# A two-layer graph kernel: matmul order in the load by a table, group 1's sums in other banks, reordered copies, the last tile in 128 columns

### What does this kernel compute?

```python
def layer(h, w_self, w_neigh):
    return relu(h @ w_self.T + (A @ h) @ w_neigh.T)

A  = adj.astype(float32)
x1 = layernorm(x + (x + A @ x))
h1 = layer(x1, w_self_0, w_neigh_0)
out = layernorm(x1 + layer(h1, w_self_1, w_neigh_1))
```

### What was edited?

The order of the pieces in the load moves: the turn stands behind chunk 1 instead of 2, the product with the neighbour weights behind chunk 2 instead of 4, the split at chunk 3 instead of 5, the product with the self weights behind chunk 4 instead of 6. The held blocks are placed by a table, with the same 28 blocks in the load and 12 behind it. Row group 1 sums in banks 6 and 7. The second layer's copies for the late groups stand ahead of the next group's sum and relu. The last tile of pass 3 is multiplied in 128 columns, so that both f16 parts add up in one place of PSUM, and its two scales lie in two banks, with a signal between them. Two looks move ahead of the last split, others behind the copies, and the loads of three small weights move from the first queue to ScalarE's.

```diff
-C_STATS, C_STD, C_NORM, C_TURN, C_COPY, C_SMALL, C_SPLIT, C_SELF, C_COPY_RT = 0, 1, 1, 2, 3, 4, 5, 6, 7
-HELD_CHUNKS = {1: {6: 1}, 2: {0: 1, 3: 1, 6: 2}, 3: {0: 2, 3: 1, 6: 1, 7: 1}, 4: {0: 2, 3: 1, 6: 1, 7: 1},
-               5: {0: 2, 3: 1, 6: 1, 7: 1}, 6: {0: 2, 3: 1, 6: 1, 7: 1}, 7: {0: 2, 3: 1, 6: 1}}
+C_STATS, C_STD, C_NORM, C_TURN, C_COPY, C_SMALL, C_SPLIT, C_SELF, C_COPY_RT = 0, 1, 1, 1, 2, 2, 3, 4, 7
+HELD_AT = {
+    (1, 5): ((0, 0),), (1, 6): ((1, 0),),
+    (2, 1): ((2, 0),), (2, 4): ((0, 1),), (2, 5): ((1, 1),),
+    (3, 0): ((2, 1),), (3, 1): ((3, 0),), (3, 2): ((3, 1),), (3, 5): ((0, 2),), (3, 6): ((1, 2),),
+    (4, 0): ((2, 2), (3, 2)), (4, 1): ((4, 0),), (4, 4): ((4, 1),), (4, 5): ((0, 3),), (4, 6): ((1, 3),),
+    (5, 0): ((2, 3), (3, 3)), (5, 1): ((4, 2),), (5, 4): ((4, 3),), (5, 6): ((0, 4),),
+    (6, 0): ((1, 4), (2, 4)), (6, 1): ((3, 4),), (6, 4): ((4, 4),),
+    (7, 0): ((1, 5), (2, 5)), (7, 4): ((4, 5),),
+}
-LOOKS_BEFORE = {0: 1, 4: 5, 5: 4}
+LOOKS_AFTER = {4: 3, 5: 4}
...
-        sums1 = ps[:, 0:2, :].rearrange("p b (t c) -> p (b t) c", t=2)
+        def sums1(s):
+            bank = 6 if s == 1 else 0
+            return ps[:, bank:bank + 2, :].rearrange("p b (t c) -> p (b t) c", t=2)
...
-            sp.dma_start(wn0t_sb[:], wn0_t).then_inc(w_in, 16)
-            sp.dma_start(ws0t_sb[:], ws0_t).then_inc(w_in, 16)
-            sp.dma_start(w1t_sb[:], w1_t).then_inc(w_in, 16)
...
+                    if n == CHUNKS - 1:
+                        act.dma_start(wn0t_sb[:], wn0_t).then_inc(w_in, 16)
+                        act.dma_start(ws0t_sb[:], ws0_t).then_inc(w_in, 16)
+                        act.dma_start(w1t_sb[:], w1_t).then_inc(w_in, 16)
...
-            for g in range(1, LAST):
+            for g in range(1, HELD):
                 relu_h1(g)
                 copy_g1(g - 1)
+            for g in range(HELD, LAST):
+                copy_g1(g - 1)
+                relu_h1(g)
...
-                elif c == 0:
-                    pe.wait_ge(pass1_read, s)
+                elif c == 0 and s > 1:
+                    pe.wait_ge(pass1_read, 1 if s == 2 else s)
...
-            for b in ready[:third]:
+            for b in ready[:4]:
                 pass2_block(*b)
             turn_x1(GROUPS - 1)
-            for b in ready[third:2 * third]:
+            for b in ready[4:6]:
                 pass2_block(*b)
             neighbour_product0(GROUPS - 1)
-            for b in ready[2 * third:]:
+            for b in ready[6:]:
...
+            def last_part(sources, bank):
+
+                t = TILES - 1
+                for j in sources:
+                    for half in range(2):
+                        mm = pe.matmul(ps[:, bank, 0:D], a8[:, t // GT, j, (t % GT) * P:(t % GT + 1) * P],
+                                       g1parts[:, j, half * D:(half + 1) * D], start=(j == sources[0] and half == 0),
+                                       stop=(j == sources[-1] and half == 1))
+                return mm
...
+            pe.wait_ge(pass3_read, TILES - 4)
+            last_part(most, P3_BANKS[(TILES - 1) % 4]).then_inc(last_most, 1)
+            pe.wait_ge(g1_copied, GROUPS)
+            last_part(rest, MA).then_inc(pass3_done, 1)
...
+            for _ in range(2):
+                look()
             split_g0_lo(GROUPS - 1)
...
             sum_h1(0)
-            for g in range(LAST):
-                for _ in range(LOOKS_BEFORE.get(g, 0)):
+            look()
+            for g in range(HELD - 1):
+                sum_h1(g + 1)
+                copy_u(g)
+                peak_g1(g, peaks[:, g:g + 1])
+            for g in range(HELD - 1, LAST):
+                copy_u(g)
+                ins = peak_g1(g, peaks[:, g:g + 1])
+                for _ in range(LOOKS_AFTER.get(g, 0)):
                     look()
                 if g + 1 < LAST:
                     sum_h1(g + 1)
-                copy_u(g)
-                ins = peak_g1(g, peaks[:, g:g + 1])
...
+                        if t == TILES - 1 and step in (0, 2):
+
+                            if step == 2:
+                                dve.wait_ge(pass3_done, TILES)
+                            col = 2 + step // 2
+                            done_a = after(nc.vector.scalar_tensor_tensor(r, ps[:, MA if step else bank, 0:D],
+                                                                          inv[:, col:col + 1], r, ALU.mult, ALU.add))
+                        elif t == TILES - 1 and step in (1, 3):
+                            pass
```

More of the change, by code:

```diff
@@ L80, in held_schedule @@
 def held_schedule():
[L83 to L93, removed]
+    done = [b for blocks in HELD_AT.values() for b in blocks]
+    for (s, c), blocks in HELD_AT.items():
+        for g, j in blocks:
+            assert g < HELD and (g < s or (g == s and j < c)) and (j < s - 1 or (j == s - 1 and c > C_SPLIT))
+    assert len(done) == len(set(done))
+    return HELD_AT, [(g, j) for j in range(GROUPS) for g in range(HELD) if (g, j) not in done]
 def graph_layers(nc, x, adj_t, wn0, wn0_t, ws0_t, w1_t, x1_dram, out):
@@ L209, in graph_layers @@
         pass3_read = sem("pass3_read")
+        last_most = sem("last_most")
         var3_ready = sem("var3_ready")
@@ L332, in cast @@
                 if n == LAST * CHUNKS:
+                    act.wait_ge(cast_act, NARROW_AT)
                     act.wait_ge(cast_dve, NARROW_AT)
@@ L464, in pass1_chunk @@
                     pe.wait_ge(x_lo, c + 1)
-                elif c == 0:
-                    pe.wait_ge(pass1_read, s)
+                elif c == 0 and s > 1:
+                    pe.wait_ge(pass1_read, 1 if s == 2 else s)
                 for j in range(c * GT, (c + 1) * GT):
                     for t in range(GT):
-                        mm = pe.matmul(sums1[:, t, :], a8[:, s, j, t * P:(t + 1) * P], xparts[:, j, :],
+                        mm = pe.matmul(sums1(s)[:, t, :], a8[:, s, j, t * P:(t + 1) * P], xparts[:, j, :],
                                        start=(j == 0 and t % 2 == 0), stop=(j == TILES - 1), skip_group_check=True)
@@ L539, in _ @@
             ready = [b for b in held_rest if b[1] < GROUPS - 1]
-            third = -(-len(ready) // 3)
-            for b in ready[:third]:
+            for b in ready[:4]:
                 pass2_block(*b)
             turn_x1(GROUPS - 1)
-            for b in ready[third:2 * third]:
+            for b in ready[4:6]:
                 pass2_block(*b)
             neighbour_product0(GROUPS - 1)
-            for b in ready[2 * third:]:
+            for b in ready[6:]:
                 pass2_block(*b)
@@ L591, in _ @@
                 pass3_part(t, rest, 1).then_inc(pass3_done, 1)
-            for t in range(4, TILES):
+            def last_part(sources, bank):
[6 more added lines that the diff above has]
+                return mm
+            for t in range(4, TILES - 1):
                 pe.wait_ge(pass3_read, t - 3)
@@ L675, in cast @@
                     dve.wait_ge(cast_act, NARROW_AT)
+                    dve.wait_ge(cast_dve, NARROW_AT)
                 nc.vector.tensor_copy(a8[:, g, c * GT + ACT_TILES:(c + 1) * GT, :],
@@ L690, in norm_stats @@
                 dve.wait_ge(pass1_done, s + 1)
-                link(nc.vector.scalar_tensor_tensor(r, r, two_sx, sums1[:, :, 0:D], ALU.mult, ALU.add))
-                nc.vector.tensor_tensor(r, r, sums1[:, :, D:2 * D], ALU.add).then_inc(pass1_read, 1)
+                link(nc.vector.scalar_tensor_tensor(r, r, two_sx, sums1(s)[:, :, 0:D], ALU.mult, ALU.add))
+                nc.vector.tensor_tensor(r, r, sums1(s)[:, :, D:2 * D], ALU.add).then_inc(pass1_read, 1)
                 dve.wait_ge(pass1_read, s + 1)
@@ L840, in _ @@
                         if step == 0:
-                            dve.wait_ge(pass3_done, t + 1)
+                            if t == TILES - 1:
+                                dve.wait_ge(last_most, 1)
+                            else:
+                                dve.wait_ge(pass3_done, t + 1)
                             dve.wait_ge(u_copied, t // GT + 1)
-                        if step < 4:
+                        if t == TILES - 1 and step in (0, 2):
[6 more added lines that the diff above has]
+                            pass
+                        elif step < 4:
                             col = 2 + step // 2
```

### What does the profiler show before the change?

How to read it: one execution, slowest core, us unless ns; L and a number is a source line. 1 busy time by engine, 2 the same in 40 slices (tenths; PEclk the granted TensorE clock), 3 DMA queues, 4 the chain that set the end, 5 groups by cost and what they waited for, 6 DMA issues and landing times.

```text
span 401.2 us, 7103 instructions
## 1 busy us (share of the span) xinstructions
PE 374.1 (93%) x2808; PEld 280.1 (70%) x2808; DVE 236.4 (59%) x688; ACT 112.7 (28%) x165; POOL 0.9 (0%) x8
## 2 busy tenths in 40 slices
PE   0696999999999999999999999999999999999993
PEld 0384867667686776857744764455988888888882
DVE  4756353272613526134243588836359999999986
ACT  3654543443433424433401311014101000000010
POOL 0000000000000000000000000000000000000000
PEclk9998999999999999999999999999999999999998
DMA  7999999999899797957400000002030000000000
GB/s 294 421 416 418 421 424 415 427 396 396 319 407 380 288 393 289 373 202 289 168 26 0 2 2 0 0 2 65 41 105 29 2 28 26 29 2 26 29 34 22
DMA packets 13424, 76.28 MB, mean 190 GB/s; under 512 B 1488, under 2 KB 2512, under 8 KB 4944
## 3 DMA queue, kind: packets, MB, share of 16 engines
q1 hardware_dynamic: 12096, 73.67, 46.4%
q10 hardware_dynamic: 1296, 2.16, 1.4%
HBM read 71.63 MB, written 4.19 MB: 189 GB/s over the span
## 4 chain that ended last, share of the span: by engine, by line
PE 84%; DMA 7%; DVE 6%; SPq 1%; ACT 1%; issue 1%; DVEq 0%
PE ps L575 28%; PE ps L506 25%; PE ps L470 23%; DMA a<-in_adj_t 7%; PE ps L523 4%; PE ps L490 2%; PE ps L497 2%; PE ps L481 1%; DVE rows L719 1%; DVE a L676 1%; DVE rows L691 1%; DVE rows L692 1%; DVE rows L846 1%; DVE stats L695 1%; SPq L257 0%
## 5 line engine op out<-in xcount | busy, mean ns | idle before, releaser
L470 PE MATMUL ps<-xparts,a 128*128 128x256 f16 x1024 | 122.6, 278 | 8.2 <-ACT a L334 3.8
L470 PEld LDWEIGHTS ps<-xparts,a 128*128 128x128 fp8e4 x1024 | 101.3, 100 | 31.1 <-issue 8.2
L506 PE MATMUL ps<-a,gparts 128*128 128x512 fp8e4 x512 | 116.2, 379 | 0.0
L575 PE MATMUL ps<-stage,a 128*128 128x256 f16 x1024 | 112.6, 273 | 0.3 <-DVE rows L846 0.3
L575 PEld LDWEIGHTS ps<-stage,a 128*128 128x128 fp8e4 x1024 | 100.1, 98 | 12.3 <-DVE rows L846 0.6
L506 PEld LDWEIGHTS ps<-a,gparts 128*128 128x128 f16 x512 | 49.8, 98 | 55.9 <-issue 2.9
L846 DVE SCALAR_TENSOR_TENSOR rows<-ps,inv,rows 128x128 f32<-128x128 f32 x128 | 44.5, 347 | 6.2 <-PE ps L575 6.1
L334 ACT ACTIVATE a<-stage 128x1024 fp8e4<-128x1024 int32 x42 | 43.3, 1049 | 16.7 <-DMA stage<-in_adj_t 16.6
L676 DVE CAST a<-stage 128x1024 fp8e4<-128x1024 int32 x42 | 27.9, 685 | 17.2 <-DMA stage<-in_adj_t 17.1
L431 ACT ACTIVATE std<-mv,cols 128x1 f32<-128x1 f32 x32 | 9.4, 295 | 98.7 <-DVE mv L859 98.7
L726 DVE SCALAR_TENSOR_TENSOR gparts<-ps,scale,gparts 128x512 f16<-128x512 f32 x8 | 6.0, 751 | 48.9 <-ACT gparts L355 48.9
(11 more groups left out here) (67 smaller groups left out, 203.4 us busy)
## 6 DMA issues: line engine op xcount, KB each, us to landing
stage<-in_adj_t SPq DMA_DIRECT2D x42, 1024.0 KB, 8.7
a<-in_adj_t SPq DMA_DIRECT2D x22, 1024.0 KB, 9.8
rows<-in_x SPq DMA_DIRECT2D x4, 512.0 KB, 5.7
x_dram<-rows ACTq DMA_DIRECT2D x8, 256.0 KB, 6.8
xparts<-x_dram SPq DMA_DIRECT2D x2, 1024.0 KB, 4.9
out<-rows SPq DMA_DIRECT2D x7, 256.0 KB, 2.0
out<-rows SPq DMA_DIRECT2D x4, 64.0 KB, 1.6
w1t_sb<-in_w_t SPq DMA_DIRECT2D x1, 128.0 KB, 15.9
```

The lines of the kernel that those rows point to most:

```text
L470: mm = pe.matmul(sums1[:, t, :], a8[:, s, j, t * P:(t + 1) * P], xparts[:, j, :], start=(j == 0 and t % 2 == 0), stop=(j == TILES - 1), sk ...
L506: mm = pe.matmul(ps[:, acc_bank(g), :], gparts[:, j, part * D:(part + 1) * D], a8[:, g, j, :], start=(first and j == jg * GT and part == 0 ...
L575: mm = pe.matmul(ps[:, P3_BANKS[t % 4], part * 2 * D:(part + 1) * 2 * D], a8[:, t // GT, j, (t % GT) * P:(t % GT + 1) * P], g1parts[:, j, ...
```

### What were the times without the change?

| | |
|---|---|
| median of 3 runs | 402.85 us |
| the profiled execution | 402.96 us |
| its span in the trace | 401.2 us |
| TensorE (PE) busy | 374.1 us, 93% |
| VectorE (DVE) busy | 236.4 us, 59% |
| ScalarE (ACT) busy | 112.7 us, 28% |
| granted TensorE clock over the span | 0.993 |
| L575 weight load, 128 x 128 fp8 | 98 ns |
| L668 look, 128 x 2048 uint32 | 2290 ns, 14 times |

### What was expected?

TensorE was taken to bound the kernel, its amount of work unchanged. Gains of 2.0 (start of load), 0.7 (casts), 0.6 (copies) and 0.2 (tail) sum to 3.5 us off 402.85, so 399.4 us, range 397.4 to 401.7.

### What happened to the run time?

Change in run time: -0.52%.

The changed kernel took 400.27 us (median of 6 runs, 399.94 to 400.63) against 402.47 us before (median of 6, 401.96 to 402.94): ratio 0.9948, 95% interval 0.9938 to 0.9959. It is 2.2 us faster; 3.5 were forecast.

A forecast was written before the change was run, and what follows sets the result against it.

The forecast's parts named there:

- the start of the load: Load up to row group 2: idle banks and earlier turn, products and splits remove TensorE idle time, taken as 2.0 us.
- The one more held block: Load, ahead of row group 2: earlier turn, products and splits make one more held block fit, about 1.73 us.
- The idle banks: Load, chunk 8: its sums no longer wait for VectorE to empty two banks, which gives back 1.16 us.
- a lowered clock: Load, behind chunk 8's wait: 48 matmuls took 7.07 us, not 5.2; 1.8 us went to this or to arrivals.
- The casts: Later in the load: held blocks stand in front of both waits for VectorE's casts; 0.7 of 1.2 us is gained.
- The late copies: Second layer's late products: copies ahead of the next sum remove two waits of 0.3 us, 0.6 us in all.
- The tail: Last tile of pass 3 and VectorE's steps behind it: net gain 0.2 us.
- its term for TensorE: Last tile: 64 matmuls of 128 columns replace 32 of 256; 3.5 us both ways or 6.3, 1.0 us loss taken.
- VectorE's side: Tail: of 1.6 us from TensorE's end to the fourth partial sum's end, 1.2 go with one step left behind.
- The way to a slower kernel: Last tile's loads cost 2.8 us; turn at chunk 1 stalls seven groups 0.5 us each; 404.3 us, chance of slower 0.06.

### Why was the prediction partly right?

**The direction was right.** TensorE's work is one stream, and behind the load the gain is the idle time taken out of it. 2.2 us came, 3.5 were forecast. The main cause of the outcome: most of the gain comes from two places behind the load, and the start of the load, the largest term of the forecast, brought nothing, because there TensorE waits for operands that come no sooner. With only group 1's sums moved to idle banks the kernel took 402.41 us against 402.40, and a weight transfer moved in the same change cost 1.0 us: the changed kernel with the three weight loads put back on the first queue took 399.26 us against 400.27. With only the late copies and looks changed the kernel took 401.44 us against 402.32; with only the last tile, 401.71; with only the load part, 402.22. These are 0.9, 0.6 and 0.1 us, 1.6 together; the 0.6 left to the 2.2 is within the intervals of single runs, about 0.4 us either way each.

**The step that failed is the start of the load: 2.0 us were forecast there and nothing came.** The sum priced the order of the work and left out when its operands would be there.

- The size of it. Up to chunk 16, the first of row group 2, both kernels have done the same work. TensorE started that chunk at 57.49 us in the profiled execution of before, which was a long one, at 56.89 in the kernel with only the late copies and looks changed, whose load is that of before, and at about 57.07 in the changed kernel. So the start of the load gained 0.4 us on the long execution and lost 0.2 on the other. The one more held block that was forecast ahead of group 2 isn't there: two stand ahead of it in both kernels.
- The move of three small weight loads to ScalarE's queue was given no price. Issued behind the cast of chunk 7, the last landed at 42.26 us. The first small product of before began at 46.96 us, later than that; the new order wanted it at 41.3 us (the end of the chunk that began at 39.42, with 1.91 us). TensorE stood 1.06 us, on the chain that ended last. The product needed only the first of the three, which had landed at 36.1 us (issued at 29.0, 7.1 us to land), but it waited for a semaphore that all three count up. Chunk 11 was cast by 41.97 us, so no late arrival filled the gap. With the weights back the last chunk was done at 199.43 us instead of 200.27.
- The idle banks were to give 1.16 us. They gave none: with them alone the kernel took 402.41 us against 402.40. Chunk 8 started at 33.47 us, but the waits for chunks 9 and 10 grew to 1.70 and 0.99 us. With the idle pair given to group 2 instead, so that chunk 8 waits again, the time was 399.47 against 399.26 us. Two of those six runs took 400.94 and 401.3 us, so the banks may give something in executions in which chunk 8 is late; that is not shown.
- The wait of 3.22 us for VectorE that this rested on was from one of the longer executions. With only the late copies and looks changed, the same load waited 1.67 us. In both, VectorE empties the banks only behind its cast of chunk 8, so the later that chunk, the longer the wait: the cast began at 33.84 us and the emptying at 34.45, or at 32.70 and 33.30. The forecast named a lowered clock as one reading of the 7.07 us behind the wait. The profile bears that out for that execution: behind the pause of 3.22 us the granted clock was 0.50 from 37 to 40 us, the lower of the two levels of 1.2 and 2.4 GHz, and 48 such matmuls took 5.40 us at the full one. Behind the pause of 1.67 us it stayed at 1.00, so there the loss of 1.7 us doesn't exist and can't be given back.

**The casts came as forecast, net.** 0.7 us was forecast. From the start of chunk 16 to the end of the last chunk 143.79 us passed before, 143.77 with only the late copies and looks changed, and 143.20 in the changed kernel, 0.6 less. The two cast waits of 0.6 us went, but the split, moved ahead of the cast of a group's fifth chunk, made new ones. VectorE's cast of chunk 12 began at 44.95 us, behind a split that had waited 2.68 us for ScalarE and began at 44.28, and TensorE stood 0.51 us at 45.77 and again at 93.24 us. The Trainium skill, TensorE: Matmul & The Clock Gate, section Architectural detail: the array is 16× 32×32, not 1× 128×128, says that ScalarE and VectorE are strict in their order; the trace agrees, as that cast stands behind the split it doesn't need.

**Two small terms were not in the sum.** The held blocks behind the load, put ahead of the last small products as 4, 2 and 1, gave 0.3 us: the lead grew from 1.01 us at the last chunk to 1.30 at 237.38 us, and with only the load part changed from 0.90 to 1.19, while with only the late copies and looks changed this stretch took 37.40 us, as before. The end of the program took 0.3 back: 2.7 us passed from VectorE's last instruction to the end of the span, before 2.4, and 2.4 again with the weights back on the first queue.

**The late copies were right and too small.** 0.6 us was forecast from the waits listed, 0.9 came. The listed waits of 0.31 us are counted from the modelled end of a matmul group: from start to start, 48 matmuls and the wait took 10.83 us before and 10.36 after, 0.47 us less, and the second place gave as much (14.29 and 13.81 us).

**The tail was right in sign, and wrong in its term for TensorE.** A loss of 1.0 us was charged in case the weight load set the pace at its 98 ns. It doesn't: 56 matmuls of 128 columns, each with a load of 98 ns, took 3.14 us, 56 ns each, so the loads overlap, and 64 of them cost about 0.1 us more than 32 of 256 columns at 109 ns. VectorE's side was forecast at 1.2 us; its last instruction began 0.7 us sooner, as steps for the tile before stand in its queue between the first and the second partial sum (392.26 and 392.44 us) and ahead of the relu. Alone, the tail is worth 0.6 us (401.71 us); forecast was 0.2. The Trainium skill, TensorE: Matmul & The Clock Gate, section Back-to-back issue gap, gives about 81 ns for a load and a matmul of 128 columns in a stream, and N/2.4 + 2.5 ns, by which an estimate for 128 columns is 55.8, for an isolated one; this trace has 56 ns in the stream, and goes with the second.

**The way to a slower kernel did not come about.** It asked for weight loads that set the pace in the last tile and for a turn ahead of VectorE's normalisation that costs 0.5 us in each of seven groups. The first didn't happen. Of the second one wait is listed, 0.29 us at row group 1 in the kernel with the weights put back. An early piece did stall the in-order queue once, at the small product, but for the weights. The 404.3 us given for this way don't follow from its terms: 402.85 + 3.5 for the seven turns + 1.6 for the tail (2.8 - 1.2) - 0.7 - 0.6 is 406.7 us.

### What carries over to other kernels?

Moving a consumer earlier is worth what its latest operand allows: before an order is changed, list for each piece when every operand lands, small constants too, and what else counts up the semaphore that it waits for; issue small constants early in a bulk load that shares the memory traffic. While a stream still waits for its data, a wait for something else is mostly refilled by the next arrival; only where the next data are already there does it count in full. Read a price from start to start. And look at how the runs spread before a price is read from one profile: here 402.96 us was close to the median known then, 402.85 of three runs, and only the third, 401.96, hinted at a shorter kind of execution. A profile of that kind showed half the wait.

### What was not expected of the hardware?

- A weight load of 128 x 128 lasts 98 ns in its rows and yet lets a matmul of 128 columns start every 56 ns.
- 128 KB on a second queue took 12.3 us to land while the 16 DMA engines were full (their share from 36 to 44 us was 1.01); it was 16.0 us on the first queue, but issued at 6.4 us instead of 30.0.
- A chunk arrives about every 2.5 us, and once around 32 to 36 us a chunk comes about 1 to 1.5 us late. In some executions it is chunk 8 (cast from 33.84 us), in others chunk 9 (cast from 36.04 us behind 32.69). Where chunk 8 also waits for VectorE to empty the banks, this goes with the pause: 3.22, 3.09 and 3.22 us, and a granted clock of 0.79 to 0.80 from 36 to 44 us, in the three profiled executions with chunk 8 late, and 1.67 us at a clock of 1.00 in the one with chunk 9 late. What makes it late wasn't tried.
- In two profiled executions with the weights on ScalarE's queue 2.7 us passed from VectorE's last instruction to the end of the span, in six with them on the first queue 2.3 to 2.4. The cause is open.
